# A two-layer relational graph network with slice attention: order of the first loads, one-hot tables, low message parts, and operands of VectorE

### What is the reference?

```python
# x: 2500 nodes x 256 (f32); 40000 edges (src, dst, type), sorted by dst; 8 types
def rgcn_layer(x, W, self_w, b):
    xW  = einsum('ni,rio->rno', x, W)               # 8 products of 256x256 for every node
    msg = xW[edge_type, src]                        # one row of 256 for every edge
    return segment_sum(msg, dst, num_segments=2500) + x @ self_w + b

h = relu(rgcn_layer(layernorm(x), W1, self_w1, b1))
x = x + rgcn_layer(h, W2, self_w2, b2)
y = layernorm(x)
fx, xm = y @ W_fx + b_fx, y @ W_x + b_x             # 8 heads of 64
w   = softmax((xm @ W_slice + b_slice) / temp)      # 64 slices for each head
tok = einsum('nc,ng->gc', fx, w) / (w.sum(nodes) + 1e-5)
out = x + (w @ attention(tok @ W_q, tok @ W_k, tok @ W_v)) @ W_out + b_out
```

### What does the change do?

Five things are changed together.

1. ScalarE issues W1's loads in the order of their use, two chunks ahead of the first norm's square root, the other loads later or from SyncE; some edge arithmetic of VectorE moves one tile back.
2. Of the 336 one-hot matrices 240 are made in the build (15 instead of 21 a tile), 96 behind it in 8 instructions of 12.
3. In layer 1 the low parts are added onto the same columns as the high ones, so two zeroing products become one, and a hidden tile needs two VectorE instructions instead of four; bias and ReLU go into ScalarE's copy out of the transposed tile.
4. While GpSimd gathers, remainders, scores and the running sum of weights stay in PSUM; the biases b2 and b_out are added elsewhere, and three PSUM banks instead of two hold layer 2's chunks. A bank is free once its low part is made.
5. At the end, b_fx comes in by products with one row, the last tile's bias of the scores too; SyncE sends the last four message chunks.

```diff
-CUTS = tuple(SHARE * q // 4 for q in range(5))
+EACH = 15
+CUTS = tuple(EACH * q // 4 for q in range(5))
+BUILD_HOTS = EACH * (NT - LATE)
+LATE_GROUP = 12
...
+            def late_one_hots():
+                for first in range(BUILD_HOTS, STEPS, LATE_GROUP):
+                    one_hots(first, LATE_GROUP, ready=late_hots)
...
             nc.vector.sem_inc(tables_ready, 2)
+            late_one_hots()
...
+            load_w1(0)
+            load_w1(1)
             root(0)
+            load_w1(2)
             save_xT(0, base[:, 0, :])
+            load_w1(3)
+            act.dma_start(wx, ...)
...
             def rest(tile, c):
-                if tile:
-                    dve.wait_ge(lo_ready, (tile - 1) * CH + c + 1)
-                subtract_hi(tile, c)
+                n = tile * CH + c
+                if 0 < tile < NT:
+                    dve.wait_ge(lo_ready, n - CH + 1)
+                dve.wait_ge(hi_ready, n + 1)
+                at = build_chunk[c] if tile < NT else item_chunk[n % 3]
+                to = resid[:, c, :] if tile < NT else at[:, :]
+                nc.vector.tensor_tensor(out=pair_of(to), in0=pair_of(at[:, :]), in1=parts[:, c, :, 0, :], op=ALU.subtract).then_inc(res_ready, 1)
...
                     else:
-                        pe.wait_ge(res_ready, n - 1)
+                        pe.wait_ge(lo_ready, n - 2)
...
             def hidden(i):
-                steps.done(nc.vector.tensor_tensor(out=rows, in0=hi_mid[i % 2][:, 0:D], in1=b1_bo[:, :], op=ALU.add))
-                if i > 1:
-                    dve.wait_ge(h_ready, i - 1)
-                steps.done(nc.vector.tensor_tensor(out=total, in0=hi_mid[i % 2][:, D:2 * D], in1=rows, op=ALU.add))
-                nc.vector.tensor_tensor(out=total, in0=low_sum[i % 2], in1=total, op=ALU.add).then_inc(agg_free, 1)
-                dve.wait_ge(agg_free, i + 1)
-                nc.vector.tensor_scalar(out=rows, in0=total, scalar1=0.0, scalar2=None, op0=ALU.max).then_inc(h_ready, 1)
+                steps.done(nc.vector.tensor_copy(total, hi_mid[i % 2][:, 0:D]))
+                nc.vector.tensor_tensor(out=rows, in0=hi_mid[i % 2][:, D:2 * D], in1=total, op=ALU.add).then_inc(agg_free, 1)
...
+            def save_hidden(q):
+                act.wait_ge(tr_done, NT + q + 1)
+                for k in range(K2):
+                    last = nc.scalar.activation(base[:, NT - 1 - q, k * P:(k + 1) * P], bank["tr"][:, k * P:(k + 1) * P], ACT.Relu,
+                                                bias=b1_col[:, k:k + 1], scale=1.0)
+                last.then_inc(xT_ready, 1)
...
             def second(i):
-                second_part.done(nc.vector.tensor_tensor(out=xin[:, i % 2, :], in0=xin[:, i % 2, :], in1=b2_all[:, :], op=ALU.add))
...
+                if i < NT - 1:
+                    second_part.done(nc.vector.tensor_tensor(out=aggs[i % 2], in0=aggs[i % 2], in1=b2_all[:, :], op=ALU.add))
...
-                nc.vector.tensor_tensor(out=rows, in0=rows, in1=b1_bo[:, :], op=ALU.add).then_inc(base_ready, 1)
...
             def weights(i):
+                scores = chunk[0][:, :]
-                c.done(nc.vector.tensor_tensor(out=logit[:, :], in0=chunk[0][:, :], in1=blog[:, :], op=ALU.add))
-                c.done(nc.vector.tensor_reduce(out=hmax[:, :], in_=heads(logit[:, :]), axis=AX.X, op=ALU.max))
+                if i < NT - 1:
+                    c.done(nc.vector.tensor_tensor(out=scores, in0=scores, in1=blog[:, :], op=ALU.add))
+                c.done(nc.vector.tensor_reduce(out=hmax[:, :], in_=heads(scores), axis=AX.X, op=ALU.max))
...
+                so_far = bank["self"][:, :]
-                nc.vector.tensor_tensor(out=swsum[:, :], in0=swsum[:, :], in1=sw[:, :], op=ALU.add).then_inc(swsum_steps, 1)
+                    nc.vector.tensor_tensor(out=so_far if i < NT - 1 else swsum[:, :], in0=so_far, in1=sw[:, :], op=ALU.add).then_inc(swsum_steps, 1)
```

More of the change, by code:

```diff
@@ L90, in rgcn_slice_attention @@
         wlog = sb("wlog", [P, K2, HG])
-        b1_bo = sb("b1_bo", [P, D])
+        b1_col = sb("b1_col", [P, K2])
+        bo_all = sb("bo_all", [P, D])
         b2_all = sb("b2_all", [P, D])
@@ L96, in rgcn_slice_attention @@
         xT = sb("xT", [P, K2, P])
-        logit = sb("logit", [P, HG])
+        bfx_row = sb("bfx_row", [1, HG])
         sw = sb("sw", [P, HG])
@@ L167, in rgcn_slice_attention @@
         ttn = cut(ringf, K2, HG)
-        rnorm, cnorm = cut(ringf, HP, G), cut(ringf, HP, G)
+        rnorm = cut(ringf, HP, G)
         tokC = cut(ringf, HP, G)
@@ L188, in rgcn_slice_attention @@
         aggs, chunk = [agg2[:, 0:D], agg2[:, 512:512 + D]], [bank["c0"], bank["c1"]]
+        item_chunk = [bank[n] for n in ("c0", "c1", "self")]
         build_chunk = [bank[n] for n in ("c0", "c1", "t0", "t1")]
-        hi_mid, low_sum = [bank["agg0"], bank["agg1"]], [bank["t0"][:, 0:D], bank["t1"][:, 0:D]]
+        hi_mid = [bank["agg0"], bank["agg1"]]
         xin_full = [sem("xin_full0"), sem("xin_full1")]
@@ L265, in _ @@
             load_edges((dst, src, rel), EC - 1, ld_edges)
+            sp.dma_start(bx_col[:, :], b_x.rearrange("(a p) -> p a", p=P)).then_inc(ld_slice, 16)
+            sp.dma_start(bsl, b_slice.rearrange("(a n) -> a n", a=1).to_broadcast([P, G])).then_inc(ld_slice, 16)
+            sp.dma_start(temp_all, temperature.rearrange("a h b c -> a (h b c)").to_broadcast([P, H])).then_inc(ld_slice, 16)
+            for h2 in range(2):
+                sp.dma_start(bd["s"][h2 * C:(h2 + 1) * C, h2 * C:(h2 + 1) * C], W_slice).then_inc(ld_slice, 16)
+            sp.dma_start(wself[0][:, :, :], self_w1.rearrange("(k p) m -> p k m", p=P)).then_inc(ld_self[0], 16)
             n = 0
-            for t, a in ((b1_bo, b1), (b2_all, b2)):
-                sp.dma_start(t[:, :], a.rearrange("(a n) -> a n", a=1).to_broadcast([P, D])).then_inc(ld_small, 16)
-                n += 1
+            sp.dma_start(b1_col[:, :], b1.rearrange("(k p) -> p k", p=P)).then_inc(ld_small, 16)
+            sp.dma_start(b2_all[:, :], b2.rearrange("(a n) -> a n", a=1).to_broadcast([P, D])).then_inc(ld_small, 16)
+            n += 2
             for name, w in (("q", W_q), ("k", W_k), ("v", W_v)):
@@ L273, in _ @@
                     n += 1
-            sp.dma_start(bfx_col[:, :], b_fx.rearrange("(a p) -> p a", p=P)).then_inc(ld_small, 16)
+            sp.dma_start(bfx_row[:, :], b_fx.rearrange("(a n) -> a n", a=1)).then_inc(ld_small, 16)
             n += 1
@@ L306, in announce @@
                 for c in range(ET):
+                    if layer == 0 and c == BUILD_HOTS - NT + 1:
+                        sp.wait_ge(late_hots, (STEPS - BUILD_HOTS) // LATE_GROUP)
                     earlier = layer * len(range(c % RING, ET, RING))
@@ L311, in _ @@
             announce(0)
+            for c in range(CH):
+                sp.wait_ge(lo_ready, (2 * NT - 1) * CH + c + 1)
+                sp.dma_start(msg_tiles[1][0, :, c * 2 * ROW:(c + 1) * 2 * ROW],
+                             parts[:, c, :, :, :].rearrange("p r h d -> p (r h d)")).then_inc(part_sent[c], 16)
             announce(1)
@@ L397, in _, with load_w1 @@
         def _(act):
-            for c in range(CH):
+            def load_w1(c):
                 for k in range(K2):
@@ L422, in hi @@
             def hi(tile, c):
-                act.wait_ge(chunk_mm, tile * CH + c + 1)
-                at = build_chunk[c] if tile < NT else chunk[c % 2]
+                n = tile * CH + c
+                act.wait_ge(chunk_mm, n + 1)
+                at = build_chunk[c] if tile < NT else item_chunk[n % 3]
                 nc.scalar.copy(parts[:, c, :, 0, :], at[:, :].rearrange("p (r d) -> p r d", r=2)).then_inc(hi_ready, 1)
             def mid(tile, c):
-                act.wait_ge(res_ready, tile * CH + c + 1)
-                nc.scalar.copy(parts[:, c, :, 1, :], resid[:, c, :].rearrange("p (r d) -> p r d", r=2)).then_inc(mid_ready, 1)
+                n = tile * CH + c
+                act.wait_ge(res_ready, n + 1)
+                at = resid[:, c, :] if tile < NT else item_chunk[n % 3][:, :]
+                nc.scalar.copy(parts[:, c, :, 1, :], at.rearrange("p (r d) -> p r d", r=2)).then_inc(mid_ready, 1)
             def transform(j):
@@ L441, in transform @@
                     mid(j, c)
+            load_w1(0)
+            load_w1(1)
             root(0)
+            load_w1(2)
             save_xT(0, base[:, 0, :])
+            load_w1(3)
+            act.dma_start(wx, W_x.rearrange("(k p) m -> p k m", p=P)).then_inc(ld_slice, 16)
             for j in range(NT):
                 transform(j)
-                if j == 3:
+                if j == 4:
                     act.wait_ge(wxT_mm, 1)
@@ L468, in split @@
                 if c == 0 and q not in EARLY:
-                    save_xT(NT + q, base[:, NT - 1 - q, :])
+                    save_hidden(q)
                 act.wait_ge(part_sent[c], (NT + q) * 16)
@@ L472, in split @@
                 if c == 2 and q + 1 in EARLY:
```

(149 more changed lines are left out.)

26 lines of the change are left out of this document (7 added, 19 removed).

### What does the profiler show before the change?

One profiled execution on the slowest core, in us unless ns is written; L12 is line 12 of the kernel. 1 busy time (PEld: TensorE's weight loads), 2 busy tenths in 40 slices (PEclk: granted clock), 3 DMA queues, 4 the chain that ended last, 5 costly groups with the idle time before them and its releaser, 6 DMA issues.

```text
span 1088.4 us, 13002 instructions
## 1 busy us (share of the span) xinstructions
PE 825.0 (76%) x3134; PEld 428.8 (39%) x3134; DVE 437.0 (40%) x822; ACT 283.2 (26%) x508; POOL 724.0 (67%) x731
## 2 busy tenths in 40 slices
PE   5989997598889898887546478877777665755688
PEld 2444333244434443333212244444444333422367
DVE  3789986154434443341000355544424220400332
ACT  2456654032323332331000133432313110200110
POOL 3467766777777777777775377777777777777100
PEclk9999999699999999998855789998878885856889
DMA  6445655787778787886654555555555555555202
GB/s 194 178 174 218 222 217 208 227 260 249 245 248 265 238 270 239 257 266 182 194 157 120 168 164 163 166 160 160 165 160 160 163 156 158 155 157 158 75 20 75
DMA packets 81229, 201.64 MB, mean 185 GB/s; under 512 B 16200, under 2 KB 30140, under 8 KB 81180
## 3 DMA queue, kind: packets, MB, share of 16 engines
q0 software_dynamic: 40064, 123.12, 40.2%
q1 hardware_dynamic: 22948, 40.84, 10.5%
q10 hardware_dynamic: 18168, 37.11, 9.0%
HBM read 135.53 MB, written 65.47 MB: 185 GB/s over the span
## 4 chain that ended last, share of the span: by engine, by line
PE 40%; DMA 22%; issue 11%; DVE 11%; POOL 11%; ACT 3%; ACTq 1%; DVEq 0%; POOLq 0%; SPq 0%
DMA ring<-msg,idx 21%; POOL ring L359 11%; PE c L968 10%; PE agg L1062 9%; PE agg L1064 5%; DVE area L610 4%; PE c L1168 3%; PE t L1025 3%; ACT area L425 2%; PE t L1065 2%; PE c L1018 2%; PE agg L1073 2%; DVE onehot L624 2%; DMA msg<-area 1%; DVE xn L601 1%
## 5 line engine op out<-in xcount | busy, mean ns | idle before, releaser
L359 POOL DMA_INDIRECT ring<-msg,idx x626 | 608.4, 972 | 215.2 <-issue 133.9
L1062 PE MATMUL agg<-ring,onehot 128*128 x996 | 183.4, 330 | 120.0 <-SPq L309 108.0
L968 PE MATMUL c<-area,base 128*128 128x512 f32 x480 | 228.8, 621 | 10.6 <-ACT base L414 8.4
L1064 PE MATMUL agg<-ring,onehot 128*128 x332 | 136.4, 427 | 85.2 <-SPq L309 74.9
L1062 PEld LDWEIGHTS agg<-ring,onehot 128*128 x996 | 106.0, 106 | 197.1 <-issue 169.3
L366 POOL TENSOR_TENSOR area<-area 128x512 bf16<-128x512 f32 x80 | 110.4, 1380 | 71.2 <-ACT area L429 71.2
L968 PEld LDWEIGHTS c<-area,base 128*128 128x128 f32 x480 | 89.2, 198 | 125.2 <-issue 86.0
L425 ACT CAST area<-c 128x512 bf16<-128x512 f32 x120 | 70.0, 583 | 214.5 <-PE c L968 183.1
L429 ACT CAST area<-area 128x512 bf16<-128x512 f32 x160 | 99.3, 621 | 66.4 <-DVE area L610 65.2
L610 DVE TENSOR_TENSOR area<-c,area 128x512 f32<-128x512 f32 x120 | 82.8, 690 | 83.9 <-ACT area L425 83.6
L1065 PE MATMUL t<-ring,onehot 128*128 x332 | 99.4, 299 | 0.0
(11 more groups left out here) (162 smaller groups left out, 668.1 us busy)
## 6 DMA issues: line engine op xcount, KB each, us to landing
msg<-area SPq DMA_DIRECT2D x80, 384.0 KB, 2.3
msg<-area ACTq DMA_DIRECT2D x80, 384.0 KB, 4.2
ring<-msg,idx POOLq DMA_INDIRECT x626, 3.1
xin<-in_x SPq DMA_DIRECT2D x19, 128.0 KB, 2.6
xin<-in_x ACTq DMA_DIRECT2D x19, 128.0 KB, 2.9
out<-onehot SPq DMA_DIRECT2D x19, 128.0 KB, 1.7
area<-in_L_gnn_W ACTq DMA_DIRECT2D x8, 256.0 KB, 5.8
area<-in_L_gnn_W SPq DMA_DIRECT2D x2, 1024.0 KB, 8.5
```

Source lines behind the costliest of these rows:

```text
L359: nc.gpsimd.indirect_dma_start(ring[:, c % RING, :], None, (msg1, msg2)[layer], bass.IndirectOffsetOnAxis(ap=idx[:, at:at + 1].bitcast(u32 ...
L968: last = mm(to[:, :], node_rows(tile, k), wrel[:, k, c * CW:(c + 1) * CW], start=(k == 0), stop=(k == K2 - 1))
L1062: last = mm(aggs[i % 2], hot, rows(part * D, (part + 1) * D), start=False, stop=True, skip_group_check=True)
L1064: mm(hi_mid[i % 2], hot, rows(0, 2 * D), start=False, stop=True, skip_group_check=True)
```

### How fast was the old version?

| what | value |
|---|---|
| time, median of 3 runs | 1088.74 us (1086.31 to 1089.21) |
| the profiled execution: its time, its span | 1090.1 us, 1088.4 us |
| busy PE, DVE, ACT, POOL | 825.0, 437.0, 283.2, 724.0 us |
| build, 100 to 150 us: PE and DVE busy | 47.29 and 45.93 of 50 us |
| gathers of layer 2, 700 to 800 us: POOL busy | 76.38 of 100 us |
| chain that ended last: PE, DMA, issue, DVE, POOL | 40%, 22%, 11%, 11%, 11% |

### What was predicted before the run?

The prediction took the kernel as a row of stages with different limits: build, gathers, pause, gathers, tail. Its terms -9 - 10 + 2 - 1 - 2 gave -20 us, 1068.5 us, range 1058 to 1081.

### Did it help?

New time over old: 0.9857, so faster.

| | median us | runs | ratio to before (95% interval) |
|---|---|---|---|
| before | 1088.36 | 4 (1086.31 to 1089.21) | 1 |
| changed | 1073.38 | 4 (1071.04 to 1074.19) | 0.9857 (0.984 to 0.9875) |

What follows compares the result with a forecast made beforehand.

Steps and rivals of the forecast that it cites:

- the main mechanism: Both layers' gathers: VectorE working on SBUF beside them stretches them; keeping operands in PSUM should win back some 10 us.
- The gathers, forecast at -10 and +2 us: Gather stages of both layers: some 10 us back from operands in PSUM, 2 us returned by 96 late one-hots.
- an excess of 15 us: Both layers' gathers: time above 390 us for 312 steps each, matched to gathers stretched from 946 to 1456 ns.
- the 2 us forecast: First gathers of layer 1: the 96 late one-hots fall on them and return 2 us.
- The build, forecast at -9 us: Stage before the first gather: fewer one-hots a tile and first products some 4 us earlier, together -9 us.
- TensorE then sets the pace at 7.4 us a tile: Build: with 15 one-hots a tile VectorE saves 1.1 us, but TensorE limits tiles to about 7.4 us against 7.6.
- 4 forecast: Start of the build: with four load issues ahead of the square root, first products start some 4 us earlier.
- -4 us or more in the build: Build: 0.25 us kept on 16 tiles, some 4 us, and 1 to 2 us more where other VectorE work crowded.
- Pause and tail, forecast at -1 and -2 us: Between layers: fewer VectorE instructions and one ScalarE send less, -1 us; at the end: score bias and small steps gone, -2 us.
- The feared other side: Layer 1: stretches have another cause, late one-hots hold up hidden tiles and stall GpSimd; about 1095 us, slower 0.06.

### Why was the prediction right or wrong?

The time was forecast at 1068.5 us, 20 us below before, in a range of 1058 to 1081. Measured were 1073.4 us, 15.0 us below. Direction and range hold, and so does the main mechanism; the sizes of the terms do not. In the two profiled executions, which lie 19.1 us apart, the gathers gained 5.5 us more than forecast and the build 4.7 us less: that the total came out so near is in part luck.

**The main cause.** The kernel is faster mainly because, behind the late one-hots, VectorE's instructions beside the gathers have at most one input in SBUF. With the remainders, scores and running sum put back into SBUF, and all else as changed, the kernel took 1088.0 us, as before (1088.2 us on the same chip), and its gathers were stretched again: by 13.5 us in layer 1 and 6.2 in layer 2, against 2.9 and 0.14. These stretches are even 3.2 us more than before the change, which takes back most of the earlier start of the gathers (4.2 us) that this kernel keeps. A gather takes 0.95 us and the next follows 0.30 us later without any slack, so each stretch goes into the time. The Trainium skill, page "SBUF — State Buffer", section "SBUF: two separate sides", says that VectorE and GpSimd share a pair of ports as an exclusive lock, which VectorE also takes for an instruction with two SBUF inputs when the GpSimd operation reads SBUF. This case's trace agrees: gathers, whose indices lie in SBUF, of up to 1.46 us run on for 0.82 us after such an instruction has ended.

**The gathers, forecast at -10 and +2 us.** The mechanism was right, the size too small. The forecast put the stretches down to VectorE working on SBUF; it is two inputs in SBUF that do it. I had read an excess of 15 us over 312 steps a layer (layer 1 as 396 us, where the trace has 398.9) and expected two thirds of it back. The stretched gathers were 16.5 us, and all but 0.1 of these went. The late one-hots returned 2.9 us on the first five gathers, against the 2 us forecast. Together -13.5 us in the two profiled executions, against -8.

**The build, forecast at -9 us, measured -4.3.** This is the term that was mis-sized. The step that failed is that VectorE paces the build and that, with fewer one-hots, TensorE then sets the pace at 7.4 us a tile instead of 7.6. With 15 instead of 21 one-hots a tile VectorE's busy time fell from 36.75 to 31.55 us of 40, but an undisturbed tile went from 7.77 to only 7.74 us; with all 21 put back it was 7.77 again. A nearly full engine was taken for the one that sets the pace. In the trace ScalarE casts the high part, waits for VectorE's remainder (0.69 us) and casts the middle part before it turns to the next chunk, about 1.93 us a chunk. Four such turns make the 7.7 us of a tile, and in the undisturbed tiles no engine waits for TensorE, which itself waits some 0.4 us a tile for ScalarE. So the trace gives the turns as the pace, in the kernel before too (ScalarE waited 15.0 us of 40 for the remainder before and 15.1 after). No run confirms it: with ScalarE casting one chunk ahead the kernel took 1075.3 us, no gain, as VectorE's instructions then took longer beside GpSimd's. The earlier start was under-estimated where it arises (5.9 us at the first product against 4 forecast), but only 3.0 us of it reached the first gather when the one-hots were all made in the build (187.4 against 190.5 us); moving 96 of the 336 behind it brought 1.3 us more there. From the first tile's first cast to the last tile's the changed kernel took 160.8 us, the one before 160.1: what the build gained is the earlier start alone.

**The one-hots moved behind the build.** The forecast had this at -4 us or more in the build for 2 us in the gathers. With all of them made in the build the kernel took 1070.8 us, not distinguishable from 1073.4. No gain of this part of the change is shown.

**Pause and tail, forecast at -1 and -2 us.** Read as +0.6 and -1.9 us. Both are too small to be read: between the changed kernel and the three kernels made from it for the experiments, which hardly differ in these stages, the pause took 21.5 to 23.6 us and the tail 75.8 to 78.8 us. (The 24 us that the forecast read for the pause before were 22.4.) In the pause the hidden tile was done sooner (2.10 instead of 2.63 us from the first VectorE instruction to the first product), but the last message chunk took 3.70 instead of 2.47 us to land, with the load of b_out issued 1.3 us ahead of it; that the load is the reason was not tried.

The feared other side, late one-hots that hold up the first hidden tiles and stall GpSimd, did not come: they ended at 194.2 us, and the first hidden tile was only due at 199.3 us.

### What carries over to other kernels?

Where GpSimd issues gathers back to back and these set the pace, look at what VectorE does beside them: in this kernel it was not how busy it was that mattered but whether an instruction had both inputs in SBUF, and an operand left in PSUM cost VectorE no more than 0.01 us (0.70 instead of 0.69). Add up the excess of the stretched instructions over their median; where nothing gives slack, that sum is the gain to expect. And a share of busy time near 1 does not name the engine that sets a loop's period: see first who waits for whom, or take some of that work away and see whether the period moves.

### What did the runs show of the hardware?

Which of the two begins first decides, the gather or VectorE's instruction. In the kernel before, 60 gathers began at least 0.04 us after a VectorE instruction with two SBUF inputs that was still running 0.13 us into the gather. Each of them was longer by the time from 0.126 us after its start to that instruction's end, to within 0.01 us. Another 26 gathers met such an instruction that began later, from 0.034 us before the gather's start to 0.12 us after it: none was longer. The instruction itself then ran up to 0.07 us longer, as the running sum here beside the gather of 652.62 us:

```profile
652.62 0.94 POOL L359 DMA_INDIRECT ring<-msg,idx  x1 [0.30 <-issue]
...
652.59 0.76 DVE L846 TENSOR_TENSOR swsum<-swsum,sw 128x512 f32<-128x512 f32 x1
```

A gather can hold up another kind of VectorE instruction for longer: the norm's and the ReLU's tensor_scalar, one tensor read from SBUF and one written to it. In the kernel before, eleven of these took 0.08 to 0.25 us longer than their usual 0.41 or 0.29 us. Each began 0.47 to 0.70 us into a gather and ended 0.11 to 0.12 us after the gather's end; those that began in a gather's first 0.40 us kept their time. The norm L601 here waits so for the gather of 634.43 us, and the addition L822 behind it, with two SBUF inputs, stretches the next one:

```profile
634.43 0.95 POOL L359 DMA_INDIRECT ring<-msg,idx  x1 [0.30 <-issue]
635.69 1.08 POOL L359 DMA_INDIRECT ring<-msg,idx  x1 [0.30 <-issue]
...
634.91 0.59 DVE L601 TENSOR_SCALAR xn<-base,mv,rstd 128x256 f32<-128x256 f32 x1
635.53 0.42 DVE L822 TENSOR_TENSOR base<-base,b_bo 128x256 f32<-128x256 f32 x1
```

The Trainium skill, same page and section, says that a GpSimd operation too holds the pair for the whole instruction; for gathers the traces here show that only in part, since instructions with two SBUF inputs were held up by 0.07 us at most, and a tensor_scalar only by a gather's second half.

GpSimd's own arithmetic held VectorE up more: with ScalarE one cast ahead in the build, where GpSimd's low parts came two in a row, VectorE's 128x256 norm took 1068 instead of 414 ns and a one-hot instruction 1039 instead of 687 ns.
